# The output product of a windowed attention as three single-pass products of split operands

## The diff under test

`o_ps` (128 x 512, in PSUM) was copied to `oT` by VectorE. Now ScalarE copies it rounded to `oT_high`, between its exponentials of heads 3 and 4, and VectorE subtracts that from `o_ps` into `oT_low`. The weights are split in the same way once at the start of each layer. Four float32 matmul calls become twelve fp32r ones. In the feed-forward the normalised tokens overwrite the loaded ones (`mlp_hn` goes), so the next group's load waits until TensorE has transposed them.

```diff
-        nc.vector.tensor_scalar(m.mlp_hn[:, t], m.mlp_h[:, t], ...
+        nc.vector.tensor_scalar(m.mlp_h[:, t], m.mlp_h[:, t], ...
...
-        oT = sb("oT", [P, INNER // P, P])
+        oT = [sb("oT" + n, [P, INNER // P, P], F32R) for n in ("_high", "_low")]
+        wo = [sb("wo" + n, [P, INNER // P, D], F32R) for n in ("_high", "_low")]
...
-                    for j in range(INNER // P):
-                        mm = nc.tensor.matmul(ring[:, OUT, 0:D], oT[:, j], m.wo[:, j], start=(j == 0), stop=(j == INNER // P - 1))
+                    if not is_prv2:
+                        pe.wait_ge(sem.wo_split, layers + 1)
+                    for n, (parts, j) in enumerate((parts, j) for parts in SPLIT_PRODUCTS for j in range(INNER // P)):
+                        mm = nc.tensor.matmul(ring[:, OUT, 0:D], oT[parts[0]][:, j], wo[parts[1]][:, j],
+                                              start=(n == 0), stop=(n == len(SPLIT_PRODUCTS) * INNER // P - 1))
...
+            def high_sums(prv, is_prv2):
+                act.wait_ge(sem.o_summed, prv.count + 1)
+                if is_prv2:
+                    act.wait_ge(sem.out_made, prv.count)
+                nc.scalar.copy(oT[0][:], o_ps[:]).then_inc(sem.oT_high_made, 1)
...
                     for head in range(WH):
+                        if head == 4 and is_prv:
+                            high_sums(prv, is_prv2)
...
+                if is_prv and not is_cur:
+                    high_sums(prv, is_prv2)
...
+            nc.scalar.copy(wo[0][:], m.wo[:]).then_inc(sem.wo_high_made, 1)
...
-                    dve.wait_ge(sem.o_summed, prv.count + 1)
-                    nc.vector.tensor_copy(oT[:], o_ps[:]).then_inc(sem.oT_copied, 1)
+                    dve.wait_ge(sem.oT_high_made, prv.count + 1)
+                    nc.vector.tensor_tensor(oT[1][:], o_ps[:], oT[0][:].bitcast(F32), ALU.subtract).then_inc(sem.oT_copied, 1)
...
+            dve.wait_ge(sem.wo_high_made, layers + 1)
+            nc.vector.tensor_tensor(wo[1][:], m.wo[:], wo[0][:].bitcast(F32), ALU.subtract).then_inc(sem.wo_split, 1)
...
-                sp.wait_ge(sem.ln_applied, GT * (before + g))
+                sp.wait_ge(sem.mhT_made, GT * (before + g))
```

More of the change, by code:

```diff
@@ L101, in layernorm_tokens @@
     for t in range(GT):
-        nc.vector.tensor_scalar(m.mlp_hn[:, t], m.mlp_h[:, t], m.mlp_mv[:, t, 0:1], m.mlp_rstd[:, t:t + 1],
+        nc.vector.tensor_scalar(m.mlp_h[:, t], m.mlp_h[:, t], m.mlp_mv[:, t, 0:1], m.mlp_rstd[:, t:t + 1],
                                 ALU.subtract, ALU.mult).then_inc(sem.ln_applied, 1)
@@ L283, in step @@
                 is_cur, is_nxt, is_nxt2, is_prv = (exists(pair, odd, k) for k in (0, 1, 2, -1))
+                is_prv2 = exists(pair, odd, -2)
                 if isinstance(pair, int) and 2 * pair + odd == NT - 1:
@@ L448, in ps @@
             return ctx.enter_context(nc.psum_tensor(name + m.tag, shape, dt))
-        X, hn = m.X, m.mlp_hn
+        X, hn = m.X, m.mlp_h
         hT = sb("mhT", [P, KC, GW])
@@ L1373 @@
     w1_high_made mhT_high_made mhT_split
-    w_high_made w_split hT_split""".split()
+    w_high_made w_split hT_split wo_high_made wo_split oT_high_made""".split()
 MLP_SEMS = """mh_in w_mlp_in stats_made mv_made eps_added rstd_made ln_applied mhT_made mhT_copied ag_made gelu_made
@@ L1490, in stack @@
                 m.mlp_h = sb("mlp_h", [P, GT, D])
-                m.mlp_hn = sb("mlp_hn", [P, GT, D])
                 m.mlp_stats = sb("mlp_stats", [P, GT, nc.vector.BN_STATS_DIM])
```

## The computation

```python
def _layer(x, wqkv, qs, ksc, wo, lg, lb, w1, b1, w2, b2):   # DIM 256, 8 heads of 64, window 128
    h = shift_token(x)
    q, k, v = split(h @ wqkv, 3)
    q, k = rotary_xpos(l2norm(q) * qs, l2norm(k) * ksc)
    o = local_attention(q, k, v)          # tokens x 512
    x = x + o @ wo                        # 512 x 256: the product that the change touches
    h = layernorm(shift_token(x)) * lg + lb
    a, g = split(h @ w1 + b1, 2)
    return x + (a * gelu(g)) @ w2 + b2

x = x + 0.5 * ffn(layernorm(x))           # ffn: two such layers, on 4096 tokens
x = x + causal_attention(layernorm(x))    # 16 heads of 16, full causal
x = x + 0.5 * ffn(layernorm(x))           # the same two layers again
```

## Where the time went without the edit

| | |
|---|---|
| time, median of 3 runs (lowest to highest) | 5425.63 us (5425.5 to 5431.75) |
| span of the profiled execution | 5421.2 us |
| PE busy | 4895.7 us (90%) |
| PE weight loads (PEld) busy | 3062.0 us (56%) |
| DVE busy | 3618.5 us (67%) |
| ACT busy | 2746.1 us (51%) |
| POOL busy | 1341.3 us (25%) |
| mean granted TensorE clock | 0.958 |

### One profiled run, no edit

The page is one execution under the profiler, slowest core; times in us unless marked ns, Lnnn a source line. Parts: engine busy times, 40 slices in busy tenths (PEclk is TensorE's granted clock), DMA queues, the critical chain, the costliest instruction groups (busy, mean ns, idle before and its releaser), DMA issues. The chain is left out here.

```text
span 5421.2 us, 94387 instructions
## 1 busy us (share of the span) xinstructions
PE 4895.7 (90%) x28624; PEld 3062.0 (56%) x28624; DVE 3618.5 (67%) x8579; ACT 2746.1 (51%) x5162; POOL 1341.3 (25%) x1296
## 2 busy tenths in 40 slices
PE   6999889998977799999989999998699989899997
PEld 5887767886754233333333333332488867688776
DVE  6887337886447777777766777772688844688733
ACT  5666116664125155555555555556366631466611
POOL 4444115443139000000000000000544411444410
PEclk9999999999999599999999999999899999999999
DMA  2000100001014200000011000000100110000102
GB/s 70 17 17 30 36 15 18 17 17 48 17 51 114 33 13 14 13 13 13 14 24 14 13 13 13 13 13 20 60 18 17 34 31 13 20 17 17 36 28 70
DMA packets 197187, 145.02 MB, mean 27 GB/s; under 512 B 73464, under 2 KB 190976, under 8 KB 193792
## 3 DMA queue, kind: packets, MB, share of 16 engines
q1 hardware_dynamic: 138416, 120.60, 9.2%
q10 hardware_dynamic: 58496, 20.98, 1.5%
HBM read 82.40 MB, written 25.56 MB: 20 GB/s over the span
## 5 line engine op out<-in xcount | busy, mean ns | idle before, releaser
L1188 DVE TENSOR_REDUCE d_chunk_max<-d_s 128x1 f32<-128x512 f32 (+3 forms) x2304 | 1325.4, 639 | 231.0 <-PE d_s L1054 119.3
L1151 ACT ACTIVATE d_probs<-d_st 128x1024 f32<-128x1024 f32 (+1 forms) x1152 | 1076.4, 978 | 708.1 <-PE d_st L1084 450.4
L1051 PE MATMUL d_s<-d_k,d_q 96*128 96x512 bf16 (+3 forms) x2304 | 763.9, 381 | 64.2 <-DMA d_k<-parts_dram 62.1
L307 ACT ACTIVATE probs_s<-scores_s,nbias_s,rnorm_s 128x256 f32<-128x256 f32 x1024 | 601.4, 589 | 333.9 <-DVE nbias_s L349 333.9
L1084 PE MATMUL d_st<-d_q,d_k 99*128 99x512 bf16 (+1 forms) x2304 | 681.8, 376 | 65.4 <-issue 39.5
L1106 PE MATMUL d_o<-d_probs,d_v 128*32 128x512 f32 (+3 forms) x4608 | 620.9, 576 | 0.2 <-ACT d_probs L1151 0.2
L1051 PEld LDWEIGHTS d_s<-d_k,d_q 96*128 96x128 bf16 x2304 | 197.3, 98 | 737.3 <-DVE d_chunk_max L1188 507.4
L343 DVE CUSTOM_DVE_ANT_0 scores_s<-ring_s,masks 128x256 f32<-128x256 f32 x1024 | 382.8, 419 | 252.6 <-PE ring_s L240 242.1
L533 ACT ACTIVATE gate_s<-ag_ps_s,b 114x512 f32<-114x512 f32 x192 | 132.0, 688 | 706.7 <-PE ag_ps_s L501 706.7
L240 PE MATMUL ring_s<-kT_s,qT_s 128*128 128x256 f32 x2048 | 471.9, 384 | 10.8 <-DVE hT_low_s L334 10.8
L1228 POOL COPY d_v<-V 128x544 f32 (+1 forms) x15 | 10.0, 666 | 1778.4 <-PE d_o L1106 1778.4
(11 more groups left out here) (142 smaller groups left out, 8029.0 us busy)
## 6 DMA issues: line engine op xcount, KB each, us to landing
rope_raw_s<-in_rope_dram SPq DMA_DIRECT2D x128, 128.0 KB, 3.5
parts_dram<-c_partsT ACTq DMA_DIRECT2D x32, 384.0 KB, 3.2
d_q<-parts_dram SPq DMA_DIRECT2D x96, 128.0 KB, 4.5
d_k<-parts_dram SPq DMA_DIRECT2D x96, 128.0 KB, 7.5
h_s<-X SPq DMA_DIRECT2D x128, 64.0 KB
mlp_h_s<-X SPq DMA_DIRECT2D x32, 256.0 KB
h_s<-X SPq DMA_DIRECT2D x128, 63.5 KB
mlp_h_s<-X SPq DMA_DIRECT2D x32, 254.0 KB
```

Of the source, the lines that this page charges most:

```text
L307: nc.scalar.activation(probs[:, cur.slot, head], scores[:, head], ACT.Exp, bias=nbias[:, cur.slot, head:head + 1], scale=rnorm[:, cur.slot ...
L1051: mm = nc.tensor.matmul(s_ps[:, slot, 0:w], q[0:SROWS, b, t * P:(t + 1) * P], k[0:SROWS, b, c * GW:c * GW + w], start=True, stop=not last)
L1151: nc.scalar.activation(probs[:, n % 4, :, col:GW], st[:, n % 2, :, col:GW], ACT.Exp).then_inc(exp_made, 1)
L1188: nc.vector.tensor_reduce(chunk_max[:, t, c:c + 1], s_ps[:, slot, 0:w], AX.X, ALU.max).then_inc(s_read, 1)
```

## On the chip

Slower: a run takes 0.85% more time than it did.

The changed kernel takes 5476.32 us (median of 4 runs, 5470.66 to 5478.15) against 5428.69 us before (5425.5 to 5439.05): a ratio of 1.0085, 95% interval 1.0071 to 1.0100. It is 47.6 us slower. The profiled executions show the same difference, 5468.9 us of span against 5421.2.

A forecast was written before the change was run, and what follows sets the result against it. TensorE's nearly gapless list was taken to bound about 116 windowed-attention steps: about 0.2 us each, 23 us off, with 7 us on for the layers' weight splits and last tiles, gave 5409 us, range 5385 to 5440.

The forecast's parts named there:

- Twelve single-pass products take 1.45 to 1.55 us: Output product in windowed attention: 256-column passes paced at about 0.12 us, twelve replacing eight of 1.71 us, saving 0.15 to 0.25 us.
- TensorE works through its list almost without a gap: Full windowed-attention steps of 15.2 us: TensorE has few waits, after the q and k transposes, so a shorter output product moves the loop.
- VectorE starts 0.7 us later than its copy did.: VectorE's subtraction waits for ScalarE's copy of about 0.6 us, starts 0.7 us after its old copy at 427.41, then runs full.
- The 0.43 us ahead of the rotation product and the 0.65 us ahead of the tokens' subtraction take up the delay.: VectorE's list: the rotation product starts only 0.2 to 0.3 us late; idle 0.65 us before the tokens' subtraction absorbs the rest.
- The side named as the strongest way to slower: Addition to X, then VectorE's list become the loop, 0.25 us a step longer: 5460 us; slower by over 0.2% given 0.18.
- 7 us for the weights' split and the last tiles.: Once a layer, the split's 1.3 us and the last tile's exposed copy and subtraction: 1.5 to 2 us, four times.
- The feed-forward's later load costs nothing.: Feed-forward: the later load (3.7 us) still lands before its statistics, adding nothing.

## Review

### Why the prediction was wrong

The forecast was 5409 us, a gain of 0.2 us in each of about 116 full attention steps, less 7 us at the layers' ends. Measured were 5476 us, 48 us more than before. Point by point:

- "Twelve single-pass products take 1.45 to 1.55 us where eight passes took 1.71, so 0.15 to 0.25 us are saved." Right. The twelve take 1.54 us from the first load to the next product's, 0.19 us less than the eight counted in the same way (1.73). With the twelve products and no work for ScalarE, where VectorE makes the rounded copy itself and no remainder, the kernel took 5410.82 us against 5427.47, and a step 14.85 us instead of 15.11.
- "TensorE works through its list almost without a gap, so a shorter product moves the whole loop." True of the kernel before, and only while other loops are shorter. After the change TensorE waits about 1.2 us a step, and with the old product put back beside ScalarE's new copy the steady step is the same 15.43 us. So the forecast gain of 23 us did not come at all.
- "VectorE starts 0.7 us later than its copy did." Near. Counted from the start of VectorE's sum of squares of q and k, which comes ahead of it in each step, the copy of before began 8.39 us on (427.41 - 419.02) and the subtraction begins 9.00 us on (434.88 - 425.88): 0.61 us later.
- "The 0.43 us ahead of the rotation product and the 0.65 us ahead of the tokens' subtraction take up the delay." This is the step that failed. Both gaps did close, but the second absorbs nothing for the loop that counts. GpSimd starts from the sum of squares, which stands in VectorE's list ahead of that gap; and `nbias`, the bias that ScalarE's exponentials wait for, ends only when GpSimd's addition ends, 4.80 us after the sum of squares. And the first gap was read from a single step: it stood in 13 of 26 steps, 5.6 us together, 0.22 us a step. So the loop from one sum of squares to the next, through GpSimd, `nbias`, ScalarE and back, was 14.89 us long without waits, 0.22 under the 15.11 that a step took. A delay of 0.61 us met 0.22 us of slack; with the copy in it the loop takes 15.39 us in the step read, 15.43 on the mean.
- The side named as the strongest way to slower, VectorE's list becoming the loop at 0.25 us more a step and 5460 us, was near in size (0.32 us a step, 5476 us) and did not have GpSimd in its loop. The addition to X that it put first isn't in the loop: with that addition moved ahead of the rotation products the kernel took 5467.24 us, and 28 of its steps took 432.1 us, as in the changed kernel (423.1 before).
- "7 us for the weights' split and the last tiles." Measured were about 12 us outside the steady steps. How much of it is the split, the last tiles, the clock or chance is not shown: the gaps between layers, 12.6 us longer in the changed kernel, were 8.9 us longer with ScalarE's copy alone and no output weights split, and one of them was 8 us longer in an execution with nothing but the feed-forward changed.
- "The feed-forward's later load costs nothing." Right: that part alone took 5425.05 us against 5427.58.

The main cause: ScalarE's rounding copy of the 128 x 512 sums was put between exponentials that stand in a loop of VectorE, GpSimd and ScalarE with only about 0.2 us a step to spare, and VectorE waits for it; a step grew from 15.11 to 15.43 us, which is 36 of the 48 us. With this copy and the wait for it alone, and the float32 product, the unsplit weights and VectorE's plain copy of before (the feed-forward's part stayed in), the kernel took 5477.37 us against 5427.58, the whole of the loss. That the loop runs through GpSimd is shown by replacing its 2.93 us power by a 0.22 us addition in the changed kernel, which makes the norms wrong and changes no other instruction: 5411.54 us, 65 us less. With the copy one exponential earlier the kernel still took 5463.24 us, since the eighth exponential, for which VectorE waits as well, is late by the copy in either place. Whether the copy would cost as much if VectorE did not wait for it was not tried.

### What to carry to other kernels

When an engine's work is handed to another inside a pipelined step, follow each loop from one step to the next through all engines, and count slack only where it stands inside that loop: a gap that lies behind the instruction from which the loop leaves is worth nothing to it. Take the size of a gap from many steps, not from one. An engine that is 25% busy can be in the loop. The engine with the longest wait in the list, here TensorE for the addition to X, may only be where the delay comes to rest; moving that instruction is a cheap test.

### What the runs showed of the hardware

- VectorE's instruction with two operands in SBUF (128 x 4) was held by GpSimd's additions and products: in the four pairs read, two in a step of the kernel before and two in one of the changed kernel, it ended 0.01 to 0.02 us after GpSimd's instruction and took 0.29 to 1.03 us; at its shortest it takes 0.16 us. With GpSimd's power replaced by an addition, the mean of the 256 fell from 914 to 353 ns. The Trainium skill, "SBUF — State Buffer", section "SBUF: two separate sides", has VectorE with two SBUF inputs and GpSimd share one pair of ports as "an exclusive lock, not a bandwidth split", held for the whole instruction. These traces agree.
- fp32r products of 256 columns were paced at 0.13 us (1.54 us for twelve), those of 512 columns at 0.23 us, and float32 products of 256 columns at 0.43 us a call (1.73 us for four), in a stretch (66 to 546 us) with a granted clock of 1.00, the level of 2.4 GHz.
